# Reordering the first products of a convolution stage on one NeuronCore and writing its loop out

## What was changed

Seven edits. In the first pair, the odd blocks of the first channel's `wh` and `wl` are made ahead of the even ones, under semaphores of their own, and its even lags run before its odd ones. In every pair, all split lags of the first channel run ahead of lag 0 of the second, and the first channel is reported done before the second's remaining products. The warming matmul has 256 columns instead of 512. ScalarE does the second group's decays ahead of the first `wh`, and splits x of the second pair around the second channel's `wh`. VectorE splits x of the second pair right after `wl` of the second channel, and makes both `wl` of the next pair together in the first two pairs. The third round's kernel product moves behind the first channel's products of the second pair, and its waves behind the two `wh`. All eight bodies are written out on every engine.

```diff
-        def bodies_of(eng, body):
-
-            body(0)
-            with eng.Fori(1, BODIES - 2) as i:
+        def bodies_of(body):
+
+            for i in range(BODIES):
                 body(i)
-            body(BODIES - 2)
-            body(BODIES - 1)
+
+        def blocks(w, n, odd):
+
+            own = w[:, n, :].rearrange("p (m v t) -> p m v t", v=2, t=P)
+            return own[:, :, 1, :] if odd else own[:, 1:, 0, :]
...
             waves(0)
             split_x(0, 0)
             waves(1)
+            decays(slice(GROUP, 2 * GROUP), mag_arg[1], 1)
...
-            for h in range(2):
-                split_w(0, h)
-            decays(slice(GROUP, 2 * GROUP), mag_arg[1], 1)
+            act.wait_ge(w_first, 16)
+            nc.scalar.copy(blocks(wh, 0, True), blocks(wf, 0, True)).then_inc(wh_odd, 1)
+            nc.scalar.copy(blocks(wh, 0, False), blocks(wf, 0, False)).then_inc(wh_done, 1)
+            act.wait_ge(xt_done, 2)
+            nc.scalar.copy(xf[:, 1], ps_t[:])
+            split_w(0, 1)
+            nc.scalar.copy(xh[:, 1], ps_t[:]).then_inc(xh_done, 1)
...
                     if pair_exists(i, k + 1):
-                        split_x(i, k + 1)
+                        if i + k > 0:
+                            split_x(i, k + 1)
                         split_w(i, 2 * (k + 1))
-                        if k % 2 == 0 and makes(i):
+                        if k % 2 == 0 and makes(i) and i + k > 0:
                             waves(i * 2 + (k // 2 + AHEAD))
                         split_w(i, 2 * (k + 1) + 1)
+                        if i + k == 0:
+                            waves(AHEAD)
...
-            for h in range(2):
-                split_w(0, h)
+            dve.wait_ge(wh_odd, 1)
+            TT(blocks(wl, 0, True), blocks(wf, 0, True), blocks(wh, 0, True), ALU.subtract).then_inc(wl_odd, 1)
+            dve.wait_ge(wh_done, 1)
+            TT(blocks(wl, 0, False), blocks(wf, 0, False), blocks(wh, 0, False), ALU.subtract).then_inc(wl_done, 1)
+            split_w(0, 1)
+            split_x(0, 1)
             dve.wait_ge(limit_done, 4)
...
-                        split_x(i, k + 1)
-                    if pair_exists(i, k + 1):
+                        if i + k > 0:
+                            split_x(i, k + 1)
                         split_w(i, 2 * (k + 1))
+                        if i + k < 2:
+                            split_w(i, 2 * (k + 1) + 1)
...
-                    if pair_exists(i, k + 1):
+                    if pair_exists(i, k + 1) and i + k > 1:
                         split_w(i, 2 * (k + 1) + 1)
                     keep_pair(i, k)
...
-            for _ in range(1):
-                nc.tensor.matmul(ps_y[:, 3, :], ident[:], xf[:, 0, 0, :], start=True, stop=True)
+            nc.tensor.matmul(ps_y[:, 3, 0:2 * P], ident[:], xf[:, 0, 0, 0:2 * P], start=True, stop=True)
...
-                for h in range(2):
-                    pe.wait_ge(wl_done, i * GROUP + (2 * k + h + 1))
-                    duo_product(h, 0)
+                if i + k == 0:
+                    pe.wait_ge(wl_odd, 1)
+                    for c in (0, 2, 4):
+                        duo_product(0, c)
+                pe.wait_ge(wl_done, i * GROUP + (2 * k + 1))
+                for c in (1, 3) if i + k == 0 else range(SPLIT):
+                    duo_product(0, c)
+                if i == 0 and k == 1:
+                    kernels(AHEAD)
+                pe.wait_ge(wl_done, i * GROUP + (2 * k + 2))
+                duo_product(1, 0)
...
-                for h in range(2):
-                    for c in range(1, CH - 1):
-                        last = duo_product(h, c)
-                    last.then_inc(conv_done, 1)
+                for c in range(SPLIT, CH - 1):
+                    last = duo_product(0, c)
+                last.then_inc(conv_done, 1)
+                for c in range(1, CH - 1):
+                    last = duo_product(1, c)
+                last.then_inc(conv_done, 1)
...
-                    if k % 2 == 1 and makes(i):
+                    if k % 2 == 1 and makes(i) and i + k > 1:
                         kernels(i * 2 + (k // 2 + AHEAD))
```

More of the change, by code:

```diff
@@ L185, in build_program @@
         xl_done = sem("xl_done")
+        wh_odd = sem("wh_odd")
+        wl_odd = sem("wl_odd")
         wh_done = sem("wh_done")
@@ L326, in body1 @@
                         load_rows(sp, 0, slice(0, EARLY), early_rows)
-            bodies_of(sp, body1)
+            bodies_of(body1)
             store_y(BODIES - 1, PG - 2)
@@ L426, in body1 @@
                             pick_weights(i - 1, k // 2)
-            bodies_of(pool, body1)
+            bodies_of(body1)
             pool.wait_ge(x_added, C - 1)
@@ L481, in _ @@
             waves(1)
+            decays(slice(GROUP, 2 * GROUP), mag_arg[1], 1)
             def split_w(i, k):
[L485 to L488, removed]
+                act.wait_ge(w_loaded[(k // 2) % PG], i * 16 + (16 * (k // GROUP) + 16))
                 need(act, conv_done, i * GROUP + (k // 2 * 2 - 2))
                 nc.scalar.copy(wh[:, k % 4, P:], wf[:, k % GROUP, P:]).then_inc(wh_done, 1)
-            for h in range(2):
-                split_w(0, h)
-            decays(slice(GROUP, 2 * GROUP), mag_arg[1], 1)
+            act.wait_ge(w_first, 16)
[5 more added lines that the diff above has]
+            nc.scalar.copy(xh[:, 1], ps_t[:]).then_inc(xh_done, 1)
             def body1(i):
@@ L512, in body1 @@
                         decays(bass.ds(i * GROUP + 2 * GROUP, GROUP), mag_arg[1], i + 2)
-            bodies_of(act, body1)
+            bodies_of(body1)
             act.wait_ge(k_done, ROUNDS)
@@ L732, in body1 @@
                                               ).then_inc(tables_done, 1)
-            bodies_of(dve, body1)
+            bodies_of(body1)
             dve.wait_ge(y_done, C)
@@ L845, in body1 @@
                         nc.tensor.matmul(ps_k[:, 1, 0:B], bs[:], onehot[:], start=True, stop=True).then_inc(bias_mm, 1)
-            bodies_of(pe, body1)
+            bodies_of(body1)
             pe.wait_ge(xl_done, PAIRS)
```

## The program it belongs to

```python
# layer 0: K is (64 channels, 1024 taps), made from log_dt, C, log_A_real, A_imag
dtA = A * dt[:, None]
Ct  = Cc * (exp(dtA) - 1.0) / A
K   = 2.0 * einsum('hn,hnl->hl', Ct, exp(dtA[:, :, None] * arange(1024))).real
y   = irfft(rfft(u, 2048) * rfft(K, 2048)[None])[..., :1024] + u * D[:, None]
x   = x + y * (arange(1024) < length[:, None])
# layer 1: W and b are picked by session id
h   = gelu(einsum('bct,bch->bht', x * cmask, W_sess[sid]) + b_sess[sid])
x   = x + (einsum('bht,hs->bst', h, W2) + b2) * tmask
```

## Baseline

| | before |
|---|---|
| median of 3 runs | 425.96 us (423.19 to 428.07) |
| profiled execution, its own time | 423.74 us |
| span of the profile | 422.0 us |
| TensorE busy | 392.9 us, 93% |
| VectorE busy | 320.2 us, 76% |
| ScalarE busy | 237.2 us, 56% |
| share of TensorE in the chain that ended last | 79% |
| DMA in the chain that ended last | 10% |
| DMA engines' busy share, 30 to 60 us | 0.87 to 0.89 |
| TensorE busy, 80 to 280 us | 200.0 of 200.0 us |

### Profiler output for the unedited kernel

How to read it: one execution, slowest core, us unless ns; L and a number is a source line. 1 busy time by engine, 2 the same in 40 slices (tenths; PEclk the granted TensorE clock), 3 DMA queues, 4 the chain that set the end, 5 groups by cost and what they waited for, 6 DMA issues and landing times.

```text
span 422.0 us, 7775 instructions
## 1 busy us (share of the span) xinstructions
PE 392.9 (93%) x2264; PEld 255.1 (60%) x2264; DVE 320.2 (76%) x541; ACT 237.2 (56%) x321; POOL 215.3 (51%) x217
## 2 busy tenths in 40 slices
PE   2089999999999999999999999998999999999995
PEld 1058777887887887888788788783232323333331
DVE  6867997978978978988888785542577787778776
ACT  3565547547547547556556543520766656666662
POOL 3303243555545544644644545553366766676665
PEclk9999999999999999999999999999999999999999
DMA  2298797898898898798898897836199999989994
GB/s 62 64 272 196 228 344 222 254 336 266 222 312 236 218 336 265 193 323 232 231 320 250 234 331 219 254 81 172 25 281 291 269 265 277 292 267 268 279 309 170
DMA packets 92318, 101.99 MB, mean 242 GB/s; under 512 B 9087, under 2 KB 75783, under 8 KB 92295
## 3 DMA queue, kind: packets, MB, share of 16 engines
q1 hardware_dynamic: 60150, 85.79, 69.0%
q10 hardware_dynamic: 32144, 15.92, 13.8%
HBM read 67.84 MB, written 33.85 MB: 241 GB/s over the span
## 4 chain that ended last, share of the span: by engine, by line
PE 79%; DMA 10%; DVE 6%; issue 1%; SPq 1%; ACT 1%; ACTq 0%; POOL 0%; DVEq 0%
PE ps_y L818 34%; PE ps_y L870 14%; PE ps_t L878 12%; PE ps_y L827 7%; PE ps_y L815 6%; PE ps_t L771 6%; DMA wf<-kr 3%; DMA xin<-in_x 2%; DMA xc<-xcd 2%; DMA kr<-krow 1%; DVE z L756 1%; DMA xcd<-yst 1%; PE ps_k L778 1%; DMA ld<-in_L_cond_log_dt 1%; ACTq L447 0%
## 5 line engine op out<-in xcount | busy, mean ns | idle before, releaser
L416 POOL TENSOR_TENSOR yst<-yst,xin 128x512 f32<-128x512 f32 x63 | 82.4, 1321 | 82.6 <-DVE yst L694 81.0
L818 PE MATMUL ps_y<-wh,xh 128*128 128x384 f32 (+2 forms) x320 | 113.1, 353 | 1.3 <-DVE wl L689 1.1
L531 ACT ACTIVATE wf<-ps_y,cols 128x512 f32<-128x512 f32 x128 | 77.5, 688 | 59.4 <-PE ps_y L870 59.3
L818 PE MATMUL ps_y<-wh,xl 128*128 128x384 f32 (+2 forms) x320 | 104.3, 326 | 0.0
L818 PE MATMUL ps_y<-wl,xh 128*128 128x384 f32 (+2 forms) x320 | 103.7, 324 | 0.0
L437 POOL TENSOR_TENSOR z<-z,xc 128x512 f32<-128x512 f32 x63 | 80.0, 1270 | 43.9 <-DVE z L756 43.8
L473 ACT COPY xf<-ps_t 128x1024 f32<-128x1024 f32 x32 | 32.5, 1015 | 100.2 <-PE ps_t L771 100.0
L818 PEld LDWEIGHTS ps_y<-wh,xh 128*128 128x128 f32 x320 | 60.2, 188 | 31.4 <-issue 27.6
L689 DVE TENSOR_TENSOR wl<-wf,wh 128x896 fp32r<-128x896 f32 x64 | 72.7, 1141 | 3.1 <-ACT wh L490 2.9
L756 DVE SCALAR_TENSOR_TENSOR z<-ps_t,b_col,tmask 128x512 f32<-128x512 f32 x64 | 47.7, 746 | 36.0 <-PE ps_t L878 36.0
L401 POOL TENSOR_TENSOR wb<-ws,cols (+1 forms) x64 | 39.3, 615 | 66.1 <-issue 33.4
(11 more groups left out here) (124 smaller groups left out, 348.5 us busy)
## 6 DMA issues: line engine op xcount, KB each, us to landing
wf<-kr SPq DMA_DIRECT2D x31, 1024.0 KB, 7.7
xcd<-yst SPq DMA_DIRECT2D x127, 128.0 KB, 5.2
out<-z SPq DMA_DIRECT2D x31, 512.0 KB, 5.2
xc<-xcd SPq DMA_DIRECT2D x30, 512.0 KB, 4.3
xin<-in_x ACTq DMA_DIRECT2D x116, 128.0 KB, 5.5
xin<-in_x SPq DMA_DIRECT2D x12, 128.0 KB, 3.2
wf<-kr SPq DMA_DIRECT2D x2, 512.0 KB, 5.0
ws<-in_L_cond_W_sess SPq DMA_DIRECT2D x2, 256.0 KB, 10.2
```

What stands on the lines that cost most here:

```text
L416: nc.gpsimd.tensor_tensor(own, own, xin[:, k // 2, k % 2], ALU.add).then_inc(x_added, 1)
L531: nc.scalar.activation(hid[:, k % 4, b, :], ps_h[:, k % 2, b, :], ACT.Gelu, bias=cols[:, k // 2, b:b + 1]).then_inc(hid_done, 1)
L818: last = nc.tensor.matmul(dst, v[:, xs, h, cols], lags(w, (2 * k + h) % 4, c, duos), start=(c == 0 and t == 0), stop=False)
```

## Measured

About level: a run takes 0.4% more time than it did.

The changed kernel takes 426.48 us (median of 20 runs, 423.66 to 428.69) against 424.32 us for the kernel before (20 runs beside it, 422.47 to 428.07). The ratio is 1.004, with a 95% interval of 1.0021 to 1.0059: it is slower by 0.4%. The profiled execution took 426.98 us with a span of 425.2 us. In the experiments two executions, one of the kernel before and one with both waits taken away, ran in a slower state at 431 us, and the medians and ratios leave them out.

What follows compares the result with a forecast made beforehand. The prediction took TensorE to bound the first stage from about 30 us on. 2 us earlier, less 1 to 2 us handed back, left about 1 us or 0.2%: 424.7 us, between 421.4 and 427.6 us.

Steps and rivals of the forecast that it cites:

- The front: First two pairs: warming matmul saves about 1.0 us, 1.13 us of idle time is filled; TensorE comes about 2 us earlier.
- The lead turned into waiting: At the bias product (until 43.34 us) and later x wait: 2 us gained become waiting; earlier loads leave none to 1 us.
- The sixth pair's wait: Transpose that waited 0.74 us for x: holds TensorE until 61.03 us, ended by a transfer the early products do not set.
- VectorE's tables: Moved splits delay VectorE's third kernel row and tables; next taps land 2 to 3 us late: 428 us; slower by over 1%: 0.07.
- The order of products: In every pair: the products' order does not alter the work of a pair.
- The loop: Written-out loop: two pairs take 16.13 us inside the loop and in written-out bodies alike, so nothing is won there.

Runs made afterwards that it cites:

- both waits taken away: Changed kernel with the bias product behind the third pair and x of the fourth pair loaded early by the sync queue: 423.88 us, ratio 1.0008 to the kernel before.
- a third kernel: Kernel before with lags 1 to 4 of the second channel of the second pair left out: 424.47 us, ratio 1.0017 to the kernel before.
- a fourth: Kernel before with only the products' order changed, the first channel's split lags ahead of the second's lag 0: 424.06 us, ratio 1.0003.

## Afterwards

### Why the prediction was wrong

**The main cause.** The change made TensorE reach its third pair early and stand still longer there. A small product of the biases waits for a load that lands near 43.6 us, and the transposes behind it for x: 2.78 + 0.37 = 3.15 us of idle time where there were 0.64 us. Behind this pause the granted clock was 0.50, the level of 1.2 GHz, from 46 to 49 us, and the pair took 9.45 us instead of 7.93 us: 1.52 us lost. With the pause filled by spare products, all waits for loads as they were, that pair took 7.94 us and the kernel 425.23 us instead of 426.48 us. And of the twenty executions of the changed kernel the two that hardly lost any clock (a mean of 0.999) took 423.7 us, the others 426.6 us in the median, against 424.32 us for the kernel before.

**The front: right.** The prediction said that a halved warming product and the first channel's leading products bring TensorE about 2 us earlier to the end of its first two pairs. TensorE had finished them at 40.86 us instead of 42.70 us, 1.84 us ahead.

**The lead turned into waiting: right, but taken as free.** The prediction said that the 2 us would be handed back at a wait for a load whose time the products do not set. The load landed near 43.6 us in the changed kernel and 43.3 us in the kernel before, and with 1.8 us of work left out just ahead of it in the kernel before, the product behind it still started at 43.35 us. The step that failed is the next one: the prediction took the worst case of this waiting to be no gain, and put at nothing what a longer pause does to TensorE's clock. It cost 1.52 us. The Trainium skill, page "TensorE: Matmul & The Clock Gate", section "Part 1: The HAM clock gate (the "warmup" mystery)", states that the array runs at 1.2 or at 2.4 GHz according to how busy it has been. The trace agrees with that: 1.00 ahead of the pause, 0.50 behind it, 1.00 again from about 49 us.

**The second load: not seen.** The prediction named the load of the biases and the sixth pair's x. It missed that x of the fourth pair lands at nearly the same time: with the product of the biases moved a pair later, the transposes waited 2.37 us for it, the clock fell all the same, and the kernel took 426.25 us. With both waits taken away the kernel took 423.88 us, not distinguishable from the kernel before (ratio 1.0008, 0.9983 to 1.0034).

**The sixth pair's wait: only partly as said.** It was to hold TensorE until 61.03 us. In the changed kernel TensorE came there at 62.14 us and did not wait, while the kernel before did; so the deficit fell there from 2.26 to 1.11 us, and part of what the clock had cost came back.

**VectorE's tables: the strongest rival, a small part here.** The prediction's way to a slower kernel was that the moved splits make VectorE's tables and the next taps late, for 2 to 3 us. In the changed kernel TensorE waited 0.18 us for such a table near 71 us, and behind the second pair it never waited for taps. With the pause filled this wait was 0.75 us, with the product of the biases a pair later 1.17 us, and in the kernel before there was none. So it is real, and it takes back part of what is won ahead of it; whether the moved splits cause it was not tried.

**The order of products: wrong by a little.** The prediction said it does not alter the work of a pair. Two pairs take 16.17 us instead of 16.13 us with the order alone changed, 0.6 us over the stage. Why the new order is slower by 0.02 us a pair was not tried.

**The loop: right as to pace.** Written out alone it left 16.13 us for two pairs and 424.73 us for the kernel, a ratio of 1.001 (0.998 to 1.004).

**The sum.** The two profiled executions lie 3.2 us apart, and at the last pair's transposes the changed one was 3.30 us behind. The parts are: TensorE 0.74 us behind once the late loads had landed, 1.52 us for the clock, 1.15 us back at the sixth pair's x, 0.24 us in the next two pairs, where the wait for VectorE's table is, 0.43 us for the order over the next 22 pairs, and 1.52 us in the last pair, where x came late. The last one comes and goes: that wait was 1.32 us here, 0.79 us with the loop alone written out, 0.18 us with the product of the biases moved, and absent in the kernel before and with the pause filled. Whether the change makes it more frequent stays open. So does how the 2.16 us between the medians divide: 0.91 us of it was left with the pause filled, and the intervals of the two ratios overlap (1.0001 to 1.0043 and 1.0021 to 1.0059); the profiles are single executions, and the fall of the clock is in some of them and not in others.

**The number.** 426.48 us lies inside the range given, but that is luck. The forecast of 424.7 us was 1.3 us below a starting time of 425.96 us from three runs; twenty runs gave 424.32 us. The direction was wrong: 1.3 us faster was forecast, 2.16 us slower was measured.

### What to carry to other kernels

Before making work ahead of a wait faster, find out what ends the wait: if it is a load that this work does not start, the gain is lost there until the load comes earlier, and all loads that land at about that time have to move together. Then ask what the longer pause does to TensorE: here 1.84 us of lead became pause, and the pair behind it lost 1.52 us at the lower clock. Compare the granted clock and the number of products in short windows, since busy shares look the same at both clocks.

### What the hardware showed that was not expected

- A pause of 3.15 us, and in another kernel one of 2.37 us, was followed by 1.2 GHz, while one of 2.42 us in a third kernel and one of 1.70 us in a fourth were not. These are single executions; the length of the pause alone did not decide it in them.
- In the changed kernel the clock fell about 2 us after the work had begun again: products of 384 columns stand 0.32 us apart at 46.59 us and 0.17 us apart later. With the product of the biases moved it had fallen before the transposes began at 43.03 us: eight took 1.94 us instead of 1.04 us.
- Twelve products' worth of removed work, about 1.8 us, gave no measurable gain (ratio 1.0017, 0.998 to 1.0054).
- TensorE was 3.00 of 3.00 us busy in a window at either clock, with 12 products at 1.2 GHz and with 18 at 2.4 GHz.
